# A decoder layer on one core: banks of the second-round rows, order of weight sums and scans, the small tile's rounding, the sharing of the tail, and the halves of the result

## The chip, the cores and the metric

One core of a Trainium2 chip runs the whole layer. The metric is device microseconds of one launch. Engines are named TensorE (PE, with its weight loads PEld), VectorE (DVE), ScalarE (ACT), GpSimd (POOL) and SyncE (SP, which issues all DMAs).

## The reference

```python
x = x + scan_block(layernorm(x))             # x: 8 x 100 x 512 fp32
#   g, v, d = h @ Wg.T + bg, h @ Wv.T + bv, h @ Wd.T + bd
#   xs = sigmoid(g) * tanh(v);  a = 0.001 + 0.998 * sigmoid(d)
#   s_t = a_t * s_(t-1) + xs_t               along the 100 rows of each item
x = x + cross_attention(layernorm(x), ctx)   # ctx: 8 x 722 x 512; one mask for all items
#   softmax(q k' / sqrt(512) + mask) v,  with q, k, v = linear maps of 512 to 512
x = x + ffn(layernorm(x))                    # 512 -> 2048 -> 512
#   weights: round(w / mean|w|) clipped to -1..1;  activations: int8 by the row's maximum
#   down(silu(gate(x)) * up(x)), the hidden row rounded again by its own maximum
```

## The kernel before, in words

The 800 rows (8 items of 100) lie in seven tiles, six of 128 rows and one "small" tile of 32 (`SMALL` = 3); its 32 rows are kept four times, in four groups of partitions. `NT` = 7, `KD` = 4 chunks of 512 columns, `KI` = 16 chunks and `NC` = 4 quarters of the 2048 hidden columns. Each engine has its instruction list written out by hand; nothing is planned by a program, and the engines meet through semaphores. fp32 products are made of three rounded parts (`mm3`, lines 595 to 597: hi and lo of each side); ScalarE makes the hi parts, VectorE or GpSimd subtracts for the lo parts.

**Scan stage (to about 93 us).** For each of eight column blocks `j`, `sru` makes three gate products of twelve matmuls, ScalarE takes tanh (line 1019), VectorE runs the recurrence (`sru_scan`, lines 1292 to 1317) and TensorE transposes it back (`turn_scan`, line 657) into bank 6 or 7, from where `add_scan` (line 1330) adds it to `x1`. Beside it the feed-forward weights come in: ScalarE sums absolute values (line 1030), TensorE adds these over partitions (`weight_total`, line 678), VectorE makes the scale (`weight_scale`) and rounds (lines 1350, 1352). `weight_total(0)` stands in block 3 ahead of its second gate, `weight_total(1)` in block 5. At the end of the stage the second layer norm's rows are turned (`turn_rows`, line 605, into bank 6 or 7), copied by ScalarE (line 993) and VectorE (line 1275), and multiplied by the merged query-key matrix (`q_rows`).

**Attention and feed-forward (from about 99 us).** For item `b`: `scores` (two halves of the 722 columns), softmax, `turn_p` (transposes of the probabilities), `p_hi` and `p_lo`, `pv`, `scale_y`, `turn_y`, `y_hi`, `y_lo`, and `xv` for a tile. Items 0 to 2 use whole fp32 products, later ones `mm3`; for these GpSimd subtracts the context's lo parts, `cols_lo` (line 541) and `rows_lo` (line 548). `both(b, f)` is the loop body that sets item `b` beside feed-forward tile `f = b - 2`: layer norm and int16 rounding on VectorE (`ln3_stats`, `ln3_quant`), `turn_q3` (line 809), `gate_up` (line 827), `hidden` (lines 1532, 1537, 1582: tanh part times gate, times up, maximum), rounding (line 1630), `turn_hid` (line 875), `copy_hid` (line 1149), `down` (line 885), `result` (line 1651), and a store. For the small tile VectorE rounds at line 1576 and TensorE turns it at line 846, ahead of `xv`.

**Tail.** For tiles 5 and 6 the up products of five quarters (`BY_POOL`) go to GpSimd (line 585): ScalarE copies the up bank (`copy_up`, line 1135), VectorE multiplies the gate (`last_gate`, line 1590) and takes the maximum (`last_max`). VectorE rounds the first half of a hidden row (line 1636), ScalarE the second (line 1142). What orders a bank's reuse is a wait on the last reader, as in these lines:

```python
elif j >= 2 * KD - 2:
    pe.wait_ge(hT_ready, NT + 2 + e % 2)       # turn_scan of the last two blocks
...
pe.wait_ge(x1_ready, KD + 2)                   # before the first turn_rows of round two
turn_rows(NT)
...
pe.wait_ge(*((PT_hi_ready, 3 * b) if b <= WHOLE else (PT_ready, 3 * (b - WHOLE))))   # scores, b > 0
```

Of the kernel before, what the change touches and what calls it, by code (L numbers as in the profile page):

```python
# [21 lines left out]
def decoder_layer(nc, x, ctx_rows, ctx_cols, mask, WgT, bg, WvT, bv, WdT, bd, Wq, Wk, WxvT,  # L22
# [34 lines left out]
    TOTAL_AT = {3: 0, 5: 1}  # L57
# [4 lines left out]
    with ExitStack() as ctx:  # L62
# [145 lines left out]
        h3T = r_raw.at("h3T", [P, KD, P], BF16)  # L208
# [86 lines left out]
        ctx_ready = sem("ctx_ready")  # L295
        s_mm = [sem(f"s_mm{i}") for i in range(2)]
# [37 lines left out]
        hidT_ready = sem("hidT_ready")  # L334
        part_mm = sem("part_mm")
# [5 lines left out]
        LN3 = 9  # L341
        HQ = NC + 4
# [4 lines left out]
        BY_POOL = [(NT - 2, 2), (NT - 2, 3), (NT - 1, 0), (NT - 1, 1), (NT - 1, 2)]  # L347
# [33 lines left out]

        def turned(n):

            w = ROWS[n % NT]
            return bank[6 + n % 2][:, 0:KD * w].rearrange("p (k s) -> p k s", k=KD)
# [27 lines left out]
        def p_bank(b, i):  # L413

            return bank[2 + i] if b == 1 else bank[i]
# [11 lines left out]
        def _(sp):  # L427
# [78 lines left out]
            for par in range(2):  # L506
                sp.wait_ge(stored[par], 16 * ((NT + 1 - par) // 2 + 1))
# [3 lines left out]
        def _(pool):  # L511
# [32 lines left out]
            def rows_lo(b, par, parts=(0, 1, 2)):  # L544
                for n in parts:
                    r, j0, j1 = ROW_PARTS[n]
# [42 lines left out]
        def _(pe):  # L589
# [9 lines left out]
            def turn_rows(n):  # L599

                bk = bank[6 + n % 2]
# [19 lines left out]
            def sru(j, i0=0, i1=3, k0=0, k1=KD):  # L621

                h, e = divmod(j, KD)
                for i in range(i0, i1):
# [10 lines left out]
                    if i == 2 and j in TOTAL_AT:  # L635
                        pe.wait_ge(wstep, 3 * TOTAL_AT[j] + 1)
# [6 lines left out]
            def turn_scan(j):  # L643
# [6 lines left out]
                elif j >= 2 * KD - 2:  # L650
                    pe.wait_ge(hT_ready, NT + 2 + e % 2)
# [8 lines left out]
            def q_rows(h, t0, t1):  # L660
# [3 lines left out]
                for t in range(t0, t1):  # L664
# [4 lines left out]
                    for k in range(KD):  # L669
                        mm = mm3(bank[2 * h + t][:, 0:HALF[h]], M_hi[:, k, cols_of(t)], M_lo[:, k, cols_of(t)],  # L670
                                 hT_hi[h][:, k, :], hT_lo[h][:, k, :], k == 0, k == KD - 1)
                    mm.then_inc(q_mm, 1)
# [19 lines left out]
            for j in range(2 * KD - 1):  # L692
# [26 lines left out]
            q_rows(0, 0, 1)  # L719
            turn_scan(2 * KD - 1)  # L720
            q_rows(0, 1, KD)

            def scores(b, hf, k0=0, k1=KD):
# [11 lines left out]
                elif k0 == 0 and hf == 0 and b > 0:  # L735
# [1090 lines left out]
```

## Time and profile before

| | |
|---|---|
| median of 3 runs | 303.35 us (301.45 to 304.02) |
| the profiled execution | 304.07 us, span 302.0 us |
| busy: TensorE, its weight loads | 276.5 us (92%), 200.8 us (66%) |
| busy: VectorE, ScalarE, GpSimd | 216.2 us (72%), 147.8 us (49%), 100.3 us (33%) |
| moved by DMA | 46.58 MB, mean 154 GB/s |

The profile is of one execution. A row of time begins with the start in us from the span's start and the duration; "x4" means that several instructions are merged in one row; in square brackets stands how long the engine had been idle and what ended that. The duration of a matmul's row includes the time until its last column is out, so that starts, not durations, give the pace.

### The profile page before, as it was taken

How to read it: one execution, taken by the hardware profiler on the slowest of the kernel's cores; microseconds unless marked ns; L12 is line 12 of the kernel's file. 1: busy time of each engine (PE TensorE's matmuls, PEld its weight loads, DVE VectorE, ACT ScalarE, POOL GpSimd, SP SyncE). 2: the span in 40 equal slices, each digit the busy share in tenths (PEclk: the TensorE clock that was granted, in tenths of full speed). 3: DMA queues.
4: the chain of work that ended last, by engine and by line, in shares of the span. 5: the costliest groups of instructions: out<-in, count | busy, mean ns of one | idle time of the engine just before them, and what ended most of it. 6: DMA issues, size and time to landing. Idle time of an engine off the chain costs nothing.

```text
span 302.0 us, 4088 instructions
## 1 busy us (share of the span) xinstructions
PE 276.5 (92%) x1463; PEld 200.8 (66%) x1474; DVE 216.2 (72%) x467; ACT 147.8 (49%) x230; POOL 100.3 (33%) x73
## 2 busy tenths in 40 slices
PE   7999998999698999988988999999997699999984
PEld 7679997999598596545547557648756447653441
DVE  2667796968748599513579888788778787729980
ACT  1466399720556332325244954654743734515562
POOL 1107550003001000004314684494395580900620
PEclk9999997999799999999999999999999999999999
DMA  6999980077009983537453044442548000000001
GB/s 248 391 377 418 324 332 4 1 269 289 0 7 371 327 271 147 181 114 256 136 191 105 0 135 151 146 135 103 191 135 268 26 11 0 0 36 1 0 3 71
DMA packets 23267, 46.58 MB, mean 154 GB/s; under 512 B 1338, under 2 KB 9530, under 8 KB 22222
## 3 DMA queue, kind: packets, MB, share of 16 engines
q1 hardware_dynamic: 23246, 46.31, 44.8%
q8 instruction: 12, 0.20, 0.3%
q14 instruction: 9, 0.07, 0.1%
HBM read 44.66 MB, written 1.64 MB: 153 GB/s over the span
## 4 chain that ended last, share of the span: by engine, by line
PE 64%; DVE 22%; issue 5%; ACT 4%; POOL 4%; DVEq 0%; POOLq 0%; ACTq 0%
PE bank L827 9%; PE bank L595 8%; PE bank L597 7%; PE bank L596 7%; PE bank L885 6%; PE bank L776 5%; PE psS L744 4%; PE psS L595 3%; PE psS L596 3%; PE psS L597 3%; PE bank L682 2%; DVE scanT L1310 2%; DVE hst L1268 2%; PE bank L605 2%; DVE hqi L1576 1%
## 5 line engine op out<-in xcount | busy, mean ns | idle before, releaser
L541 POOL TENSOR_TENSOR ctxT_lo<-ctxT_raw,ctxT_hi 128x1448 fp32r<-128x1448 f32 (+1 forms) x10 | 32.9, 3289 | 54.2 <-ACT ctxT_hi L1070 54.2
L548 POOL TENSOR_TENSOR ctx_lo<-ctx_raw,ctx_hi 128x1536 fp32r<-128x1536 f32 (+2 forms) x15 | 35.5, 2394 | 13.1 <-ACT ctx_hi L1077 13.1
L1125 ACT ACTIVATE tt<-bank,col 128x512 f32<-128x512 f32 x23 | 15.8, 687 | 23.7 <-PE bank L827 19.7
L595 PE MATMUL bank<-hT_hi,w_lo 128*128 128x384 f32 (+1 forms) x64 | 23.9, 374 | 0.0
L597 PE MATMUL bank<-hT_hi,w_hi 128*128 128x384 f32 (+1 forms) x64 | 23.0, 359 | 0.0
L596 PE MATMUL bank<-hT_lo,w_hi 128*128 128x384 f32 (+1 forms) x64 | 23.0, 359 | 0.0
L885 PE MATMUL bank<-w_down,hidT 128*128 128x512 bf16 x91 | 21.0, 379 | 2.2 <-ACT hidT L1149 2.0
L827 PE MATMUL bank<-w_gate,h3T 128*128 128x512 bf16 x83 | 21.9, 379 | 1.1 <-DVE h3T L1524 0.8
L827 PE MATMUL bank<-w_up,h3T 128*128 128x512 bf16 x87 | 22.5, 379 | 0.1
L526 POOL TENSOR_SCALAR veps<-mv 128x3 f32<-128x3 f32 (+1 forms) x4 | 2.1, 518 | 59.2 <-DVE mv L1261 59.2
L534 POOL TENSOR_TENSOR w_lo<-w_raw,w_hi 128x512 fp32r<-128x512 f32 x9 | 12.7, 1437 | 18.0 <-ACT w_hi L1008 18.0
L1070 ACT ACTIVATE ctxT_hi<-ctxT_raw 128x1448 fp32r<-128x1448 f32 (+1 forms) x10 | 14.1, 1409 | 8.1 <-DMA ctxT_raw<-in_ctx_cols 8.1
L1275 DVE TENSOR_TENSOR hT_lo<-bank,hT_hi 128x512 fp32r<-128x512 f32 (+1 forms) x14 | 8.8, 631 | 13.0 <-ACT hT_hi L993 12.8
L595 PE MATMUL psS<-ctxT_hi,qs_lo 128*100 128x362 f32 (+1 forms) x40 | 14.5, 363 | 3.2 <-issue 2.1
L885 PEld LDWEIGHTS bank<-w_down,hidT 128*128 128x128 bf16 x96 | 8.9, 98 | 11.8 <-ACT hidT L1149 1.7
L1109 ACT ACTIVATE ys<-bank,col 100x512 f32<-100x512 f32 x8 | 5.5, 683 | 22.4 <-PE bank L597 15.4
L827 PEld LDWEIGHTS bank<-w_gate,h3T 128*128 128x128 bf16 x88 | 8.3, 97 | 11.2 <-issue 1.4
L827 PEld LDWEIGHTS bank<-w_up,h3T 128*128 128x128 bf16 x88 | 8.6, 98 | 10.4
L1532 DVE SCALAR_TENSOR_TENSOR hid<-tt,bank 128x512 f32<-128x512 f32 x18 | 12.3, 682 | 4.0 <-ACT tt L1125 4.0
L1077 ACT ACTIVATE ctx_hi<-ctx_raw 128x1536 fp32r<-128x1536 f32 (+2 forms) x15 | 14.9, 1061 | 0.0
L1149 ACT ACTIVATE hidT<-bank 128x1024 bf16<-128x1024 int16 x12 | 12.1, 1023 | 4.5 <-PE bank L875 4.5
L1445 DVE TENSOR_TENSOR yT_lo<-bank,yT_hi 128x400 fp32r<-128x400 f32 (+6 forms) x14 | 5.9, 418 | 11.3 <-ACT yT_hi L1116 11.3
(233 smaller groups left out, 762.0 us busy)
## 6 DMA issues: line engine op xcount, KB each, us to landing
ctx_raw<-in_ctx_rows SPq DMA_DIRECT2D x7, 1280.0 KB
ctxT_raw<-in_ctx_cols SPq DMA_DIRECT2D x7, 724.0 KB, 4.7
ctxT_raw<-in_ctx_cols SPq DMA_DIRECT2D x7, 720.0 KB, 8.6
raw<-in_w_gateT SPq DMA_DIRECT2D x1, 4096.0 KB, 20.7
raw<-in_w_downT SPq DMA_DIRECT2D x1, 4096.0 KB, 14.9
w_down<-in_w_upT SPq DMA_DIRECT2D x2, 1024.0 KB, 20.6
raw_rest<-in_w_upT SPq DMA_DIRECT2D x2, 1024.0 KB, 23.4
x<-in_x SPq DMA_DIRECT2D x2, 768.0 KB, 8.0
```

Source lines behind the costliest of these rows:

```text
L534: pool.tensor_tensor(w_lo[:, i, :, cols_of(e)], w_raw[:, i, :, cols_of(e)], as_f32(w_hi[:, i, :, cols_of(e)]), ALU.subtract).then_inc(w_re ...
L541: pool.tensor_tensor(ctxT_lo[:, :, t0:t1], ctxT_raw[:, :, t0:t1], as_f32(ctxT_hi[:, :, t0:t1]), ALU.subtract).then_inc(ctxT_ready[hf], 1)
L548: pool.tensor_tensor(ctx_lo[par][0:r, j0:j1, :], ctx_raw[par][0:r, j0:j1, :], as_f32(ctx_hi[0:r, j0:j1, :]), ALU.subtract).then_inc(ctx_re ...
L595: pe.matmul(dst, w_lo, x_hi, start=start, stop=False)
L596: pe.matmul(dst, w_hi, x_lo, start=False, stop=False)
L597: return pe.matmul(dst, w_hi, x_hi, start=False, stop=stop)
L776: mm = pe.matmul(psY[0:S, :], PT_whole[0:r, j, :], ctx_whole[b][0:r, j, :], start=(j == 0), stop=(j == TT - 1))
L827: mm = pe.matmul(gu_bank(f, c)[i][0:n, :], h3T[:, k, 0:n], w[:, k, c * 512:(c + 1) * 512], start=(k == 0), stop=(k == KD - 1))
L885: mm = pe.matmul(to[0:n, :], hidT[:, i, 0:n], w_down[:, i, :], start=(i == 0), stop=(i == KI - 1))
L1070: act.activation(ctxT_hi[:, :, t0:t1], ctxT_raw[:, :, t0:t1], ACT.Copy).then_inc(ctxT_hi_ready[hf], 1)
L1077: act.activation(ctx_hi[0:r, j0:j1, :], ctx_raw[b % 2][0:r, j0:j1, :], ACT.Copy).then_inc(ctx_hi_ready, 1)
L1125: act.activation(tt[c % 2][:, :], gu_bank(f, c)[0], ACT.Tanh, scale=sg[par]).then_inc(t_ready, NC if f == SMALL else 1)
```

## The change

- `turn_rows` of round two goes to the other one of banks 6 and 7 (`turn_bank`); its first wait is for one addition fewer; the transposed scans of the last two blocks wait for the lo parts in the opposite order.
- `weight_total(0)` moves behind the second gate of block 3, and the two first transposed scans behind it; `weight_scale(0)` moves behind `sru_scan(2)`; `add_scan(5)` moves ahead of a weight rounding; `weight_abs(2, 1)` moves behind the last tanh; half a query tile moves ahead of the last transposed scan.
- Item 2's transposed probabilities go to banks 2 and 3; the row transposes are interleaved with scores chunk by chunk; one scores chunk moves ahead of `pv(1)`; `turn_q3(0)` moves ahead of the last part of `pv(2)`; `turn_hid(0, 0)` and the small tile's transposes move into the next `both`, behind `turn_p`.
- The small tile is rounded by ScalarE (`round_small`); the last row part of item 5 (`LAST_PART`) is subtracted by VectorE; the group-sum constants (`sel`) are made later.
- In the tail all four up products of tile 5 go to GpSimd, `turn_q3(last)` goes into the middle of a gate product, the first halves of the turned hidden rows are copied in two pieces, the last half by VectorE, and the last product, its result and its store are made in two column halves. `h3T` has two buffers.

```diff
-        h3T = r_raw.at("h3T", [P, KD, P], BF16)
+        h3T = [r_raw.at(f"h3T{i}", [P, KD, P], BF16) for i in range(2)]
-        BY_POOL = [(NT - 2, 2), (NT - 2, 3), (NT - 1, 0), (NT - 1, 1), (NT - 1, 2)]
+        BY_POOL = [(NT - 2, 0), (NT - 2, 1), (NT - 2, 2), (NT - 2, 3), (NT - 1, 0), (NT - 1, 1), (NT - 1, 2)]
+        LAST_PART = (SMALL + 2, 2)
+        def turn_bank(n):
+            return bank[6 + (n + n // NT) % 2]
-            return bank[2 + i] if b == 1 else bank[i]
+            return bank[2 + i] if b in (1, 2) else bank[i]
...
# SyncE: store
+                if f == NT - 1:
+                    for half in range(2):
+                        over = slice(half * D // 2, (half + 1) * D // 2)
+                        sp.wait_ge(res_ready, f + half + 1)
+                        sp.dma_start(out.rearrange("b s d -> (b s) d")[START[f]:START[f + 1], over],
+                                     res[f % 2][0:ROWS[f], over]).then_inc(stored[f % 2], 16)
+                    return
...
# TensorE: scan stage
-                    pe.wait_ge(hT_ready, NT + 2 + e % 2)
+                    pe.wait_ge(hT_ready, NT + 3 - e % 2)
...
                 if j == 3:
+                    sru(j, 1, 2)
+                    pe.wait_ge(tanh_ready, 3 * (j - 2) + 3)
+                    weight_total(0)
                     turn_scan(0)
                     turn_scan(1)
-                if j in TOTAL_AT:
-                    pe.wait_ge(tanh_ready, 3 * (j - 2) + 3)
-                    weight_total(TOTAL_AT[j])
-                sru(j, 1, 3)
+                    sru(j, 2, 3)
+                else:
+                    if j == 5:
+                        pe.wait_ge(tanh_ready, 3 * (j - 2) + 3)
+                        weight_total(1)
+                    sru(j, 1, 3)
...
-            pe.wait_ge(x1_ready, KD + 2)
+            pe.wait_ge(x1_ready, KD + 1)
             turn_rows(NT)
             sru(2 * KD - 1, 0, 1)
+            pe.wait_ge(x1_ready, KD + 2)
             turn_rows(NT + 1)
...
             q_rows(0, 0, 1)
+            q_rows(0, 1, 2, 0, KD // 2)
             turn_scan(2 * KD - 1)
-            q_rows(0, 1, KD)
+            q_rows(0, 1, 2, KD // 2, KD)
+            q_rows(0, 2, KD)
...
# TensorE: items 1 to 3
             turn_p(1)
+            scores(2, 1, 0, 1)
             pv(1)
-            scores(2, 1, 0, KD // 2)
+            scores(2, 1, 1, KD // 2)
...
-            pv(2)
+            pv(2, (0, 1))
             turn_q3(0, False)
+            pv(2, (2,))
             gate_up(0, 0)
...
# TensorE: the last product
+            def down_last(to):
+                n = ROWS[NT - 1]
+                for half in range(2):
+                    over = slice(half * D // 2, (half + 1) * D // 2)
+                    for i in range(KI):
+                        if half == 0 and i == KI // 2:
+                            pe.wait_ge(hidT_ready_v, 1)
+                        elif half == 0 and i in HID_PARTS:
+                            pe.wait_ge(hidT_ready, 2 * (NT - 2) + 3 + HID_PARTS.index(i) + 1)
+                        mm = pe.matmul(to[half][0:n, over], hidT[:, i, 0:n], w_down[:, i, over], start=(i == 0), stop=(i == KI - 1))
+                    mm.then_inc(down_mm, 1)
...
-            for c in range(NC):
+            for c in range(NC - 1):
                 gate_up(f, c)
-            turn_q3(last, False)
+            gate_up(f, NC - 1, lambda: turn_q3(last, False))
...
# ScalarE: both(b, f)
+                if b == WHOLE:
+                    copy_hid(f - 1, 0, bank[3])
                 if f - 1 == SMALL:
+                    copy_hid_small(bank[3])
                     copy_part(bank[5])
...
+                if f == SMALL:
+                    scale_y(b)
+                    round_small()
+                    y_hi(b)
+                    cols_hi(b + 2, 0)
+                    softmax(b + 1)
+                    return
...
+            def round_small():
+                act.wait_ge(hsc_ready, SMALL + 1)
+                act.wait_ge(hid_turned, 2 * SMALL)
+                act.activation(hqi[:, 0:512], hid[:, 0:512], ACT.Copy, scale=hsc).then_inc(hqi_ready, 1)
...
# VectorE: both(b, f)
                 if f == SMALL:
+                    r, j0, j1 = ROW_PARTS[LAST_PART[1]]
+                    dve.wait_ge(ctx_hi_ready, 3 * (b - WHOLE) + 3)
+                    dve.tensor_tensor(ctx_lo[b % 2][0:r, j0:j1, :], ctx_raw[b % 2][0:r, j0:j1, :], as_f32(ctx_hi[0:r, j0:j1, :]),
+                                      ALU.subtract).then_inc(ctx_ready_v, 1)
                     hidden_small(f)
                     quant_small(f, f % 2)
...
# VectorE: tail
-            hidden(f, 0)
-            hidden(f, 1, maxima=False)
-            ln3_quant(last, last % 2)
+            last_gate(f, 0)
+            ln3_norm(last, last % 2)
+            last_gate(f, 1)
+            ln3_round(last, last % 2)
             copy_q3(last)
...
-            result(last)
+            dve.wait_ge(hid_turned, 2 * last + 2)
+            dve.wait_ge(down_mm, last)
+            dve.tensor_scalar(hidT[:, KI // 2:KI, 0:n], psTi[:, 0:KI // 2 * n].rearrange("p (k s) -> p k s", s=n), 1.0, None,
+                              ALU.mult).then_inc(hidT_ready_v, 1)
...
+            for half in range(2):
+                over = slice(half * D // 2, (half + 1) * D // 2)
+                dve.wait_ge(down_mm, last + half + 1)
+                dve.scalar_tensor_tensor(res[last % 2][0:n, over], (bank[5], bank[2])[half][0:n, over], fo[last % 2][0:n, :],
+                                         x2[last % 2][0:n, over], ALU.mult, ALU.add).then_inc(res_ready, 1)
```

## Rows read from the trace of the kernel before

**Rows 1.** The page, parts 1 and 2: busy time by engine; granted clock in 40 slices.
```profile
PE 276.5 (92%) x1463; PEld 200.8 (66%) x1474; DVE 216.2 (72%) x467; ACT 147.8 (49%) x230; POOL 100.3 (33%) x73
...
PEclk9999997999799999999999999999999999999999
```

**Rows 2.** Order of time, 45 to 54 us: start, duration, engine, line, operation [idle before].
```profile
47.18 0.21 ACT L1030 ACTIVATION_READ_ACCUMULATOR w_gate<-raw 128x1 f32 x1
...
47.48 0.36 PE L678 MATMUL bank<-wsum,ones 128*128 128x4 f32 x2 [1.37 <-issue]
...
48.33 0.52 PE L595 MATMUL bank<-hT_hi,w_lo 128*128 128x384 f32 x1
...
51.21 0.52 PE L595 MATMUL bank<-hT_hi,w_lo 128*128 128x384 f32 x1
...
51.97 0.33 PE L595 MATMUL bank<-hT_hi,w_lo 128*128 128x384 f32 x1
...
53.18 0.33 PE L596 MATMUL bank<-hT_lo,w_hi 128*128 128x384 f32 x1
```

**Rows 3.** Order of time, 75 to 93 us, TensorE and VectorE.
```profile
77.69 0.69 DVE L1352 TENSOR_SCALAR w_up<-w_up 128x2048 bf16<-128x2048 int16 x1
...
79.04 1.11 PE L605 MATMUL bank<-ident,hst 128*128 128x128 f32 x4 [2.92 <-DVE x L1330]
...
81.88 0.59 DVE L1292 SCALAR_TENSOR_TENSOR tg<-tg,tv 128x416 f32<-128x416 f32 x1
...
84.16 0.25 DVE L1317 TENSOR_SCALAR scanT<-scanT 128x96 f32<-128x96 f32 x1
...
85.59 0.69 DVE L1275 TENSOR_TENSOR hT_lo<-bank,hT_hi 128x512 fp32r<-128x512 f32 x1 [1.18 <-ACT hT_hi L993]
...
92.27 0.66 PE L657 MATMUL bank<-ident,scanT 128*128 128x128 f32 x4 [0.78 <-DVE scanT L1317]
```

**Rows 4.** Order of time, 130 to 153 us, TensorE.
```profile
139.26 0.47 PE L595 MATMUL bank<-wx_hi,yT_lo 128*128 128x512 f32 x1 [0.17 <-DVE yT_lo L1445]
...
143.70 0.38 PE L595 MATMUL psS<-ctxT_hi,qs_lo 128*100 128x362 f32 x1 [0.92 <-issue]
...
152.10 0.81 PE L827 MATMUL bank<-w_gate,h3T 128*128 128x512 bf16 x3 [0.82 <-DVE h3T L1524]
```

**Rows 5.** Order of time, 215 to 232 us, GpSimd, VectorE and TensorE.
```profile
217.02 5.85 POOL L548 TENSOR_TENSOR ctx_lo<-ctx_raw,ctx_hi 128x1536 fp32r<-128x1536 f32 x2 [1.02 <-ACT ctx_hi L1077]
...
222.06 0.69 DVE L1545 SCALAR_TENSOR_TENSOR hid<-tt,bank 128x512 f32<-128x512 f32 x1 [1.12 <-ACT tt L1125]
...
224.12 6.52 POOL L541 TENSOR_TENSOR ctxT_lo<-ctxT_raw,ctxT_hi 128x1440 fp32r<-128x1440 f32 x2
...
226.50 4.42 DVE L1576 TENSOR_SCALAR hqi<-hid,col 128x512 int16<-128x512 f32 x1
...
227.44 0.41 PE L595 MATMUL psS<-ctxT_hi,qs_lo 128*100 128x360 f32 x1 [1.13 <-POOL ctxT_lo L541]
...
230.98 0.40 PE L846 MATMUL bank<-ident_b,hqi 128*128 128x128 bf16 x4 [0.96 <-DVE hqi L1576]
```

**Rows 6.** Order of time, 31 to 45 us, VectorE's scan of the first two blocks.
```profile
33.53 1.79 DVE L1310 TENSOR_TENSOR_SCAN scanT<-td,tg 128x384 f32<-128x384 f32 x1
...
42.98 0.96 DVE L1310 TENSOR_TENSOR_SCAN scanT<-td,tg 128x384 f32<-128x384 f32 x1
```

**Rows 7.** Order of time, 272 to 302 us, VectorE, GpSimd, ScalarE and TensorE.
```profile
275.89 0.69 DVE L1537 TENSOR_TENSOR hid<-hid,bank 128x512 f32<-128x512 f32 x1
...
287.52 1.72 POOL L585 TENSOR_TENSOR hid_last<-hid_last,ups 128x512 f32<-128x512 f32 x1 [0.68 <-DVE hid_last L1590]
...
288.89 1.94 ACT L1149 ACTIVATE hidT<-bank 128x1024 bf16<-128x1024 int16 x2 [0.46 <-PE bank L875]
...
295.39 3.40 PE L885 MATMUL bank<-w_down,hidT 128*128 128x512 bf16 x15 [0.90 <-ACT hidT L1149]
...
298.83 0.75 DVE L1651 SCALAR_TENSOR_TENSOR res<-bank,col,x 128x512 f32<-128x512 f32 x1 [4.44 <-PE bank L885]
```

More of the change, by code:

```diff
@@ L599, in turn_rows @@
             def turn_rows(n):
-                bk = bank[6 + n % 2]
+                bk = turn_bank(n)
                 w = ROWS[n % NT]
@@ L668, in q_rows @@
                         pe.wait_ge(q_ready, KD)
-                    for k in range(KD):
+                    for k in range(k0, k1):
                         mm = mm3(bank[2 * h + t][:, 0:HALF[h]], M_hi[:, k, cols_of(t)], M_lo[:, k, cols_of(t)],
                                  hT_hi[h][:, k, :], hT_lo[h][:, k, :], k == 0, k == KD - 1)
-                    mm.then_inc(q_mm, 1)
+                    if k1 == KD:
+                        mm.then_inc(q_mm, 1)
             def weight_total(m):
@@ L817, in gate_up @@
                     pe.wait_ge(h3T_ready, f + 1)
-                if c >= 2 and not last:
+                if c >= 2 and f < NT - 2:
                     pe.wait_ge(hid_ready, NC * f + c - 1)
+                elif c >= 2 and not last:
+                    pe.wait_ge(pg_ready, NC * f + c - 1)
+                    pe.wait_ge(up_copied, c - 1)
                 if c >= 1 and last:
                     pe.wait_ge(pg_ready, NC * f + c - 2)
-                    pe.wait_ge(up_copied, c)
+                    pe.wait_ge(up_copied, c + 2)
                 for i, (w, done) in enumerate(((w_gate, gate_mm), (w_up, up_mm))):
@@ L826, in gate_up @@
                     for k in range(KD):
-                        mm = pe.matmul(gu_bank(f, c)[i][0:n, :], h3T[:, k, 0:n], w[:, k, c * 512:(c + 1) * 512],
+                        if halfway is not None and i == 1 and k == KD // 2:
+                            halfway()
+                        mm = pe.matmul(gu_bank(f, c)[i][0:n, :], h3T[f % 2][:, k, 0:n], w[:, k, c * 512:(c + 1) * 512],
                                        start=(k == 0), stop=(k == KD - 1))
@@ L911, in both @@
                 scores(b + 1, 1, KD // 2, KD)
-                if f == SMALL:
-                    turn_hid_small(bank[3])
-                else:
+                if f != SMALL:
                     turn_hid(f, 0, bank[3])
                 xv(b - 1)
+            n = NT + SMALL
             scores(0, 0, 0, KD - 1)
-            for n in (NT + SMALL, NT + SMALL + 1):
-                pe.wait_ge(x1_ready, 2 * KD)
-                turn_rows(n)
+            pe.wait_ge(x1_ready, 2 * KD)
+            turn_rows(n)
             scores(0, 0, KD - 1, KD)
-            for n in (NT + SMALL + 2, NT + SMALL + 3):
-                pe.wait_ge(hT_ready, n - 1)
-                turn_rows(n)
-            scores(0, 1)
+            turn_rows(n + 1)
+            scores(0, 1, 0, 1)
+            pe.wait_ge(hT_ready, n + 1)
+            turn_rows(n + 2)
+            scores(0, 1, 1, 2)
+            pe.wait_ge(hT_ready, n + 2)
+            turn_rows(n + 3)
+            scores(0, 1, 2, KD)
             q_rows(1, 0, KD // 2)
@@ L955, in _ @@
             xv(1)
-            turn_hid(0, 0, bank[3])
             for b in range(3, B - 1):
@@ L1148, in copy_hid @@
                     act.wait_ge(down_mm, f)
-                act.activation(hidT[:, half * KI // 2:(half + 1) * KI // 2, 0:n],
-                               at.bitcast(I16)[:, 0:KI // 2 * n].rearrange("p (k s) -> p k s", s=n),
-                               ACT.Copy).then_inc(hidT_ready, 1)
+                k0, pieces = half * KI // 2, 2 if f >= NT - 2 and half == 0 else 1
+                w = KI // 2 // pieces
+                for i in range(pieces):
+                    act.activation(hidT[:, k0 + i * w:k0 + (i + 1) * w, 0:n],
+                                   at.bitcast(I16)[:, i * w * n:(i + 1) * w * n].rearrange("p (k s) -> p k s", s=n),
+                                   ACT.Copy).then_inc(hidT_ready, 1)
+            def round_small():
+                act.wait_ge(hsc_ready, SMALL + 1)
+                act.wait_ge(hid_turned, 2 * SMALL)
+                act.activation(hqi[:, 0:512], hid[:, 0:512], ACT.Copy, scale=hsc).then_inc(hqi_ready, 1)
             def copy_hid_small(at):
@@ L1228, in _ @@
             softmax(3)
-            copy_hid(0, 0, bank[3])
             for b in range(3, B - 1):
@@ L1236, in _ @@
             y_hi(b)
-            tanh_gate(f, 0, f % 2)
-            tanh_gate(f, 1, f % 2)
-            for c in range(2, NC):
+            for c in range(NC):
                 tanh_gate(f, c, f % 2)
-                copy_up(c - 2)
+                copy_up(c)
             for c in range(NC):
@@ L1244, in _ @@
                 if c < NC - 1:
[L1245 removed]
+                    copy_up(NC + c)
             round_second(f, hid)
[L1247 removed]
+            copy_hid(f, 0, psY)
             copy_hid(f, 1, psT)
@@ L1250, in _ @@
             copy_hid(last, 0, bank[3])
-            copy_hid(last, 1, psT)
         @block.vector
```

116 lines of the change are left out of this document (67 added, 49 removed).

## The prediction

> **What bounds the kernel now.** First the page's engine totals: TensorE is busy for 276.5 of the 302.0 us [rows 1], so everything outside it is worth at most 25.5 us, plus what its work loses to a lower clock. Then the line of the granted clock under it: of 40 slices of 7.55 us two, the seventh and the eleventh, stand at 7 tenths, the others at 9 or more [rows 1]. Last the order of time around each idle stretch of TensorE, because an idle stretch of an engine this full goes straight into the end. The profiled execution took 304.07 us (302.0 of span, 2.07 around it), 0.72 above the median of 303.35. The sum below is made against 304.07.
>
> **Weight sum put behind a gate of the scan stage (45 to 53.5 us).** TensorE stands 1.37 us until the sum of absolute weights can start at 47.48; ScalarE's last partial sum lands at 47.39 [rows 2]. Right after that idle the clock is at its lower level, 1.2 GHz: ten matmuls start 0.32 us apart from 48.33 to 51.21; from 51.97 to 53.18 eight start 0.173 apart [rows 2]. The change runs twelve more matmuls (12 x 0.173 = 2.1 us) before the sum, and moves the two scan transposes behind it. The twelve end near 47.0, so some 0.4 us of waiting for ScalarE is left: 1.37 - 0.4 = 1.0. The transposes' own small wait for VectorE, 0.3, goes too. If the clock stays up, the ten steps give back 10 x (0.32 - 0.173) = 1.5 more, which I count, as the remaining wait is a third of the one that preceded the fall. **2.8 us**; ends 1.0 (clock falls anyway) and 3.2. VectorE's scale step moves behind its scan, which now need not wait for it; nothing queued there gets later. ScalarE's order there is unchanged.
>
> **Second-round rows in other banks (75 to 93 us).** TensorE stands 2.92 us, for VectorE to empty the bank that it has itself just filled; VectorE first rounds weights until 78.38 [rows 3]. With the other bank the transpose waits for an addition that is long done: the 2.92 go, and so does the fall of the clock that follows (the eleventh slice; 7 tenths of 7.55 us is at most 2.3 lost, and I take 1.6, as the first fall's steps give). But a new wait comes. The first transposed scan must now wait for the last of the three row tiles of this group, not the second. That chain, on the old times: rounding, now behind the moved addition, ends at 79.1; VectorE takes 0.7 for the first tile's rest, 0.5 for normalising, then the scan (81.88 to 84.41 is 2.5 [rows 3]) to 82.8; ScalarE does tanh, copy, tanh, copy, where one pair kept VectorE waiting 1.18 [rows 3], so some 2.2 to 85.0; VectorE's rest of 0.69 [rows 3] ends at 85.7. TensorE, unstopped, is there at 84.0 and waits 1.7. Then transposes 0.35, a query tile (twelve matmuls, 2.1) and the half tile that the change puts ahead (six, 1.04): the second transposed scan starts at 89.2, where it was 92.27 after an idle of 0.78 [rows 3]. VectorE's last scan ends at 88.2, so that wait is covered. 92.27 - 89.2 = 3.1, and 1.04 of query work that came after is already done: **4.1 us**; ends 2.4 (clock falls in the new wait) and 5.8 (no new wait). The second partial sum of the last weight matrix moves on ScalarE from before the tanh to behind it; the sum that reads it comes after the row transposes and scores, so nothing waits.
>
> **First score tiles, other banks for the third item (101 to 153 us).** The third item's transposes go to banks that the next scores don't use, so the 0.92 us before them go [rows 4]; the q3 transposes slip in before the last context chunk, which covers the 0.82 us for VectorE's copy [rows 4]: **1.7 us**, ends 0.9 and 1.9. Moving a score chunk ahead of the second item's product fills the short idle ahead of it, but I count nothing: the first output product, at 139.26, already waits 0.17 for VectorE at the end of a chain that starts from that product's end [rows 4], and the moved chunk only leaves more idle there. The interleaved row transposes at 101 us and the moved int16 transposes at 165 us I also count at nothing, since VectorE's rest of the last tile, and its rounding, come last there: 0 to 0.5 together. The group-sum constants (two short VectorE operations) move to a wait behind the weight rounding.
>
> **The small tile (217 to 241 us).** VectorE's rounding of 128x512 takes 4.42 us, and ends just after GpSimd's two subtractions that run from 224.12 to 230.64 [rows 5]. TensorE pays 0.96 for it, and 1.13 for the first of those subtractions [rows 5]. The change gives the rounding to ScalarE (bounds 0.4, VectorE's share without the hold, and 0.97, ScalarE's copy of 1024 columns [rows 7]; I take 0.6, and ScalarE has it done before the transposed output needs it), moves its transposes into the next item's wait, and hands GpSimd's last part (82x512) to VectorE. What TensorE then waits for next is GpSimd's column part (222.87 + 0.6 for VectorE's turn + 6.52 / 2 = 226.7 [rows 5]), so 0.7 of the 1.13 go; 0.96 and the 0.4 of transposes [rows 5] go whole: **2.0 us**, ends -0.9 and 2.7. Both ends hang on when VectorE's part gets through. It reads two operands in the same memory that GpSimd reads, and at 33.53 a VectorE scan with two such operands took 1.79 beside GpSimd, against 0.96 with GpSimd idle at 42.98 [rows 6]. Here GpSimd's instruction in progress ends at 222.87 [rows 5]; VectorE gets in there, or loses to the next one too, as the 4.42 row did at 227.4. I take the first, since the scan was held for 0.8, less than one instruction of GpSimd. ScalarE's two copies of the small tile now stand ahead of the next item's row copies; that is hidden by tile 4's gate and up products, which TensorE does before it reads those rows, and would cost the copies' own 1.2 without them.
>
> On the SBUF part the Trainium skill, page "SBUF — State Buffer", section "Who interferes with whom", says that a VectorE instruction with two SBUF inputs contends with GpSimd's reads, and that whoever holds the shared port keeps it for the whole instruction. The trace agrees (1.79 against 0.96). By it the edit would cost what the first rival below gives.
>
> **The tail (272 us to the end).** On VectorE the up products of tile 5's first two quarters (0.69 each [rows 7]) leave the way of the last tile's normalising: its int16 rows, transposes and first matmuls come 1.3 earlier. GpSimd takes them; its seven products, the longest of the trace 1.72 [rows 7], end by about 288.5, before VectorE's maxima reach them. At the very end half-tile copies of 0.97 (two in 1.94 [rows 7]) become quarters, so the last product starts 0.5 earlier, and the closing 0.75 on VectorE [rows 7] is 0.4 for a half: 0.35. The last product becomes 32 matmuls of 256 columns for 16 of 512: the same 3.4 us [rows 7] if a step goes with its columns, twice that if not; the rows above go with columns (0.173 for 384, 3.40 / 15 = 0.22 for 512), so I take no change. SP issues two stores for one; the first is hidden, the second is like the old. **2.1 us**; ends -1.3 and 2.8.
>
> Sum: 2.8 + 4.1 + 1.7 + 2.0 + 2.1 = 12.7; 304.07 - 12.7 = 291.4, or 290.7 on the median's footing. With the 0 to 0.5 left out I say **290.5 us**.
>
> **Rivals.**
> 1. *GpSimd keeps VectorE out* until its column part ends at 226.2. For: the 4.42 row lost at such an edge [rows 5]; against: the scan at 33.53 was held for 0.8 only [rows 6]. The subtraction ends at 226.7; the small tile's chain, 4.4 from its first product at 222.06 to the rounding at 226.50 [rows 5], ends at 231.1; ScalarE's rounding, output copies and column copy line up behind it, and the softmax that the next item needs ends at 234.7. The 2.0 become -0.9: 290.5 + 2.9 = 293.4.
> 2. *The clock falls all the same*, in what idle is left at 47 and at 84 us. Each fall costs 1.5 to 1.7 by the rows; both: 290.5 + 3.2 = 293.7. For: an idle of 1.37 was enough once; against: TensorE also stood 1.13 and 0.96 us within 4 us around 229 [rows 5], and the clock line has no fall there [rows 1].
> 3. *The idle only moves*: VectorE, which rounds and multiplies nearly without a pause from 152 us on, sets the pace, and what is won before 152 (8.6) comes back as waits for it. For: it ended the waits at 152.10 and 230.98 [rows 4, 5]. Against: its chain starts from TensorE's products and so starts earlier as well. 290.5 + 8.6 = 299.1.
> 4. *Slower*: in the tail GpSimd's seven products become the path. The first can start near 274.6 (a quarter, 1.3, ahead of the old up product at 275.89 [rows 7]), so they end at 274.6 + 7p, and have to be in by about 289. To undo 12.7 and reach 1% above the median, p must pass (14.4 + 12.7 + 3) / 7 = 4.3 us; at 4.5 the end is 290.5 + 17 = 307.5. For: they stand in one row, each waiting for ScalarE and VectorE; against: the longest in the trace is 1.72 [rows 7].
>
> **How the numbers follow.** Forecast 0.56, rivals 0.17, 0.15, 0.10 and 0.02. A change within 1% (3 us) can't be told from none. Forecast and the first two rivals are all faster than that; the third straddles 300.3, and I give 0.06 of it to faster and 0.04 to the same. So 0.94, 0.04, 0.02. The forecast's own range is 287.5 (no new wait at 84, GpSimd out of the way) to 292.5. The range reaches up over rivals 1 and 2, alone and together (296.6), and leaves out 3 and 4: 287.5 to 296.5.
>
> **What would show it.** No idle before the row transposes near 76 us; one of some 1.7 before the transposed scan that follows; granted clock full in both stretches; no wait before the scores of the fourth item or its first gate product; ScalarE's 128x512 rounding under 0.7, VectorE's 82x512 subtraction ending just past GpSimd's second part; the last tile's first gate matmul 1.3 earlier after the last output product. I am wrong if TensorE's busy time rises by over 2 us, if a wait for VectorE of over 2 us appears after 152 us, or if the last product's steps don't halve.

## The result, and the profile after

The changed kernel takes **291.95 us** (median of four runs, 291.9 to 292.35), the kernel before in the same comparison 303.69 (301.45 to 304.81): ratio **0.9643, 95% interval 0.9603 to 0.9684**. The profiled execution took 291.95, with a span of 289.9, 12.1 less than before. One thing is needed to read the numbers below: the kernel before lies at 301.1 to 301.8 us in some runs (mean granted clock 0.993 to 0.999) and at 303.4 to 304.8 in others (0.983 to 0.989), its profiled execution of 304.07 among the latter, so that its median moves between 301.6 and 303.7 from comparison to comparison, and the change gains some 9.5 us against the first and 12 against the second.

The page of the changed kernel, busy time of TensorE and the granted clock [rows 1]:

```profile
PE 274.0 (95%) x1490; PEld 198.6 (69%) x1490; DVE 218.6 (75%) x467; ACT 148.4 (51%) x234; POOL 101.5 (35%) x74
...
PEclk9999999999999999999999999999999999999999
```

No slice is at 7 tenths any more, and TensorE's idle time has gone from 25.5 us to 15.9. Where it came from is read by setting the start of the same matmul in the two traces side by side:

| point, same matmul in both | before | after | gained so far | in this stretch | predicted |
|---|---|---|---|---|---|
| first gate product of the scan stage | 21.98 | 21.79 | 0.19 | 0.2 | - |
| transposed scan behind the weight sum's stretch | 68.03 | 64.78 | 3.25 | 3.1 | 2.8 |
| first score product | 99.01 | 91.47 | 7.54 | 4.3 | 4.1 |
| first output product | 139.26 | 131.61 | 7.65 | 0.1 | 0 to 0.5 |
| transposed context output of the third item | 153.60 | 144.11 | 9.49 | 1.8 | 1.7 |
| second tile's first gate product | 172.79 | 163.92 | 8.87 | **-0.6** | 0 |
| small tile: transposes of the next softmax | 234.21 | 223.39 | 10.82 | 2.0 | } 2.0 |
| next tile's int16 transposes | 240.03 | 230.76 | 9.27 | **-1.6** | } |
| end of the span | 302.0 | 289.9 | 12.1 | 2.8 | 2.1 |

Four of the stretches came out within 0.3 of their terms, and so did the first part of the small tile's. Two gave time back that the prediction did not know of, the second of them inside the small tile's own term, and the tail gave 0.7 more. The 0.2 ahead of the first point can't be put down to the change: the start of a span differs by more than that between executions, as said below. The order of time of the changed kernel at the first two places (start, duration, engine, line, operation, idle before) [rows 2, 3]:

```profile
47.28 0.35 PE L699 MATMUL bank<-wsum,ones 128*128 128x4 f32 x2 [0.51 <-issue]
...
48.37 0.34 PE L615 MATMUL bank<-hT_lo,w_hi 128*128 128x384 f32 x1
48.55 0.33 PE L616 MATMUL bank<-hT_hi,w_hi 128*128 128x384 f32 x1
...
72.82 0.66 PE L624 MATMUL bank<-ident,hst 128*128 128x128 f32 x4
...
81.39 0.69 DVE L1349 TENSOR_TENSOR hT_lo<-bank,hT_hi 128x512 fp32r<-128x512 f32 x1 [0.29 <-ACT hT_hi L1055]
...
82.22 0.63 PE L677 MATMUL bank<-ident,scanT 128*128 128x128 f32 x4 [1.05 <-DVE hT_lo L1349]
```

The wait for the weight sum is 0.51 (0.4 predicted), with steps of 0.17 right behind it; the row transposes at 72.82 wait for nothing, and the new wait for the third row tile is 1.05 (1.7 predicted).

Now the two places that gave back. Near 142 us, GpSimd, VectorE and TensorE:

```profile
141.67 3.24 POOL L558 TENSOR_TENSOR ctxT_lo<-ctxT_raw,ctxT_hi 128x1440 fp32r<-128x1440 f32 x1 [4.38 <-ACT ctxT_hi L1132]
...
142.48 2.86 DVE L1506 TENSOR_TENSOR qs_lo<-qT,qs_hi 128x400 fp32r<-128x400 f32 x1
145.27 0.68 DVE L1615 SCALAR_TENSOR_TENSOR hid<-tt,bank 128x512 f32<-128x512 f32 x1
...
146.72 1.04 PE L867 MATMUL bank<-w_gate,h3T 128*128 128x512 bf16 x4 [0.37 <-DVE hid L1620]
```

GpSimd's subtraction and VectorE's `qs_lo` before the change:

```profile
149.21 3.24 POOL L541 TENSOR_TENSOR ctxT_lo<-ctxT_raw,ctxT_hi 128x1440 fp32r<-128x1440 f32 x1 [4.26 <-ACT ctxT_hi L1070]
...
152.10 0.78 DVE L1431 TENSOR_TENSOR qs_lo<-qT,qs_hi 128x400 fp32r<-128x400 f32 x1
```

And around the small tile, 208 to 231 us [rows 5]:

```profile
208.16 5.86 POOL L567 TENSOR_TENSOR ctx_lo<-ctx_raw,ctx_hi 128x1536 fp32r<-128x1536 f32 x2 [1.01 <-ACT ctx_hi L1139]
...
211.99 2.57 DVE L1751 TENSOR_TENSOR ctx_lo<-ctx_raw,ctx_hi 82x512 fp32r<-82x512 f32 x1
...
213.97 3.76 POOL L558 TENSOR_TENSOR ctxT_lo<-ctxT_raw,ctxT_hi 128x1440 fp32r<-128x1440 f32 x1
...
217.78 0.41 PE L614 MATMUL psS<-ctxT_hi,qs_lo 128*100 128x360 f32 x1 [0.33 <-POOL ctxT_lo L558]
...
218.92 0.72 ACT L1222 ACTIVATE hqi<-hid,col 128x512 int16<-128x512 f32 x1 [0.74 <-DVE col L1653]
...
221.47 3.32 POOL L558 TENSOR_TENSOR ctxT_lo<-ctxT_raw,ctxT_hi 128x1448 fp32r<-128x1448 f32 x1 [3.75 <-ACT ctxT_hi L1132]
221.56 3.67 DVE L1506 TENSOR_TENSOR qs_lo<-qT,qs_hi 128x400 fp32r<-128x400 f32 x1
...
223.16 0.39 PE L616 MATMUL bank<-wx_hi,yT_hi 128*128 128x512 f32 x1
...
225.15 0.68 DVE L1553 TENSOR_TENSOR x<-bank,x 128x512 f32<-128x512 f32 x1
...
230.76 0.40 PE L844 MATMUL bank<-ident_b,q3i 128*128 128x128 bf16 x4 [1.29 <-DVE q3i L1593]
```

In both, VectorE's subtraction `qs_lo` (the query rows' rest, two operands in SBUF) starts beside a column subtraction of GpSimd and ends 0.43 after it. The change does not touch this instruction. Before, its five executions took 0.57 to 0.78 us; now two of five take 2.86 and 3.67 (the row of all five, before and after: least, median and longest time in ns, first and last start):

```profile
L1431 DVE TENSOR_TENSOR qs_lo<-qT,qs_hi x5: 566/567/777, 131.3 to 232.2; 128x400 fp32r<-128x400 f32 x5
```

```profile
L1506 DVE TENSOR_TENSOR qs_lo<-qT,qs_hi x5: 565/576/3665, 123.7 to 221.6; 128x400 fp32r<-128x400 f32 x5
```

Behind the first stand the hidden products of the first tile, behind the second the addition that makes the next tile's rows: its product ends at 223.55, the addition starts at 225.15, **1.55** after it could have (before, 0.04 after the product's end):

```profile
234.41 0.69 DVE L1478 TENSOR_TENSOR x<-bank,x 128x512 f32<-128x512 f32 x1 [1.65 <-PE bank L597]
```

The tail [rows 7]:

```profile
268.87 0.39 PE L844 MATMUL bank<-ident_b,q3i 128*128 128x128 bf16 x4
...
276.35 2.51 POOL L604 TENSOR_TENSOR hid_last<-hid_last,ups 128x512 f32<-128x512 f32 x2 [2.24 <-DVE hid_last L1670]
...
278.14 0.62 PE L915 MATMUL bank<-ident_b,hqi 128*128 128x128 bf16 x8 [0.84 <-ACT hqi L1204]
...
283.58 3.65 PE L941 MATMUL bank<-w_down,hidT 128*128 128x256 bf16 x32 [0.33 <-ACT hidT L1214]
...
287.27 0.48 DVE L1877 SCALAR_TENSOR_TENSOR res<-bank,col,x 128x256 f32<-128x256 f32 x1 [1.15 <-PE bank L941]
```

The int16 transposes stand 1.3 us nearer to the last output product than before (7.64 after its end, now 6.33) and cost no wait; GpSimd's products take 1.27 each and end at 278.86; the 32 half-width matmuls take 3.65 in all.

### The profile page after: what moved, and what is told of

Same layout as the page of the kernel before. It is cut to its first block and busy times, and to the rows that moved or that the text cites. A ratio compares the mean times of both kernels' runs of the same rounds, so it can differ in the third digit from the quotient of the medians.

```text
span 289.9 us, 4143 instructions
## 1 busy us (share of the span) xinstructions
PE 274.0 (95%) x1490; PEld 198.6 (69%) x1490; DVE 218.6 (75%) x467; ACT 148.4 (51%) x234; POOL 101.5 (35%) x74
## 5 line engine op out<-in xcount | busy, mean ns | idle before, releaser
L567 POOL TENSOR_TENSOR ctx_lo<-ctx_raw,ctx_hi 128x1536 fp32r<-128x1536 f32 (+2 forms) x14 | 34.2, 2468 | 12.5 <-ACT ctx_hi L1139 12.5
L867 PE MATMUL bank<-w_gate,h3T 128*128 128x512 bf16 x88 | 22.6, 379 | 0.4 <-DVE hid L1620 0.4
L614 PE MATMUL bank<-hT_hi,w_lo 128*128 128x384 f32 (+1 forms) x64 | 22.5, 352 | 0.0
L616 PE MATMUL bank<-hT_hi,w_hi 128*128 128x384 f32 (+1 forms) x64 | 22.0, 344 | 0.0
L615 PE MATMUL bank<-hT_lo,w_hi 128*128 128x384 f32 (+1 forms) x64 | 21.9, 342 | 0.0
L927 PE MATMUL bank<-w_down,hidT 128*128 128x512 bf16 x80 | 18.4, 379 | 0.8 <-ACT hidT L1214 0.8
L551 POOL TENSOR_TENSOR w_lo<-w_raw,w_hi 128x512 fp32r<-128x512 f32 x9 | 12.7, 1436 | 17.8 <-ACT w_hi L1070 17.8
L927 PEld LDWEIGHTS bank<-w_down,hidT 128*128 128x128 bf16 x80 | 7.5, 98 | 9.1 <-issue 1.2
L1333 DVE BATCH_NORM_STATS2 stats<-x 128x6 f32<-128x512 f32 (+1 forms) x14 | 9.3, 666 | 5.5 <-DMA x<-in_x 5.4
L615 PE MATMUL psS<-ctxT_lo,qs_hi 128*100 128x362 f32 (+1 forms) x40 | 13.1, 327 | 0.0
```

Of the source, the lines that this page charges most:

```text
L551: pool.tensor_tensor(w_lo[:, i, :, cols_of(e)], w_raw[:, i, :, cols_of(e)], as_f32(w_hi[:, i, :, cols_of(e)]), ALU.subtract).then_inc(w_re ...
L567: pool.tensor_tensor(ctx_lo[par][0:r, j0:j1, :], ctx_raw[par][0:r, j0:j1, :], as_f32(ctx_hi[0:r, j0:j1, :]), ALU.subtract).then_inc(ctx_re ...
L614: pe.matmul(dst, w_lo, x_hi, start=start, stop=False)
L615: pe.matmul(dst, w_hi, x_lo, start=False, stop=False)
L616: return pe.matmul(dst, w_hi, x_hi, start=False, stop=stop)
L867: mm = pe.matmul(gu_bank(f, c)[i][0:n, :], h3T[f % 2][:, k, 0:n], w[:, k, c * 512:(c + 1) * 512], start=(k == 0), stop=(k == KD - 1))
```

## The experiments

Two theories stood against each other for the time given back. One: GpSimd holds `qs_lo` (it can't go on until GpSimd's instruction ends), and what VectorE has behind it is what TensorE then waits for. The other: the waits have other ends, and would stay. The first 8 us of a span differ by up to 1.2 between the twelve traces (the first product of two weights starts at 7.3 to 8.5), so single stretches are compared besides the medians. Each kernel is the changed one with the edit shown; ratios are to the kernel before. Not undone by themselves were the third item's banks, the up products that went to GpSimd and the moved int16 transposes: for these the table's stretches stand alone.

**Both subtractions moved.**

```diff
             ln3_quant(0, 0)
+            q_lo(4)
             copy_q3(0)
             softmax_max(3, 0)
-            q_lo(4)
...
                     quant_small(f, f % 2)
+                    q_lo(b + 2)
...
-                if b < B - 2:
+                if b < B - 2 and f != SMALL:
                     q_lo(b + 2)
```

> The changed kernel with two VectorE instructions moved in its queue, nothing else: the subtraction that makes qs_lo runs ahead of the first int16 copy (141 us) and, for the small tile, right after the small tile's scale (219 us). In the trace of the change it took 2.86 us at 142.48 and 3.67 at 221.56 for 0.57 elsewhere, and ended right after GpSimd's column subtraction beside it. Theory (GpSimd holds it, and what VectorE has behind it is what TensorE then waits for): both run in 0.57; the addition of the context output starts right after its product, 1.55 earlier, and up to 0.85 comes back between 142 and 158 us: 289.5 us against 291.95, ratio to the kernel before 0.953. Rival (something else ends those waits, ScalarE's copies or the products themselves): the subtraction is short, but TensorE's waits stay: 291.5 to 292.3, ratio 0.960 to 0.966.

Measured: 290.19 (289.03 to 290.47), ratio 0.9593 (0.9535 to 0.965). The subtraction's row, and in the order of time the places behind the second one:

```profile
L1506 DVE TENSOR_TENSOR qs_lo<-qT,qs_hi x5: 551/565/576, 122.9 to 217.5; 128x400 fp32r<-128x400 f32 x5
```

```profile
222.17 0.69 DVE L1553 TENSOR_TENSOR x<-bank,x 128x512 f32<-128x512 f32 x1 [1.91 <-PE bank L616]
...
227.79 0.40 PE L844 MATMUL bank<-ident_b,q3i 128*128 128x128 bf16 x4 [1.08 <-DVE q3i L1593]
```

All five now take 0.55 to 0.58, the addition waits for its product again, and set against the changed kernel the stretch from 144 to 164 us is 0.61 shorter and the one from 223 to 231 is 1.55: what was given back. The median fell by 1.8, somewhat less than the 2.2 of the stretches and than the 2.45 expected. The hold is shown, and the other traces bear it out: in the twelve there are 16 executions of `qs_lo` that start beside a column subtraction of GpSimd, between 0.1 and 2.9 us into it, and each ends 0.43 or 0.44 after it.

**Only the second moved.** (The second and third part of the diff above.)

> Only the second of the two moves (small tile, 219 us). Theory: 1.55 us less than the change, 290.4, ratio 0.956; the wait of 0.37 before the gate product near 147 us and that of 0.76 near 158 stay. Rival as for both moves: 291.5 to 292.3.

Measured: 290.42 (289.96 to 291.29), ratio 0.9611 (0.9554 to 0.9668). The stretch at 223 us is 1.54 shorter, and the wait before the gate product near 147 us is still there (0.6).

**The old banks for the second-round rows.**

```diff
-            return bank[6 + (n + n // NT) % 2]
+            return bank[6 + n % 2]
...
-            pe.wait_ge(x1_ready, KD + 1)
+            pe.wait_ge(x1_ready, KD + 2)
             turn_rows(NT)
```

(With it go back the waits of the transposed scans and the place of the scan's addition.)

> The changed kernel with the second-round rows back in the old banks, with the old waits and the old place of the scan's addition; the half query tile stays ahead of the last transposed scan. The step as predicted (4.1 us in all, of which the moved half tile 1.0): TensorE waits about 2.9 again near 73 us, the granted clock falls after it, and the time is 3 to 4.3 above the change: 295.0 to 296.3. If the clock stays up after such a wait, 1.6 less of it comes back: 293.4 to 294.7. If the stretch was limited by what comes later, under 1: 292.5.

Measured: 296.45 (293.83 to 297.04), ratio 0.979 (0.972 to 0.9861). The row transposes in the order of time, and the stretch behind them (its length; busy us and count of TensorE, its weight loads, VectorE, ScalarE and GpSimd; the granted clock):

```profile
75.98 1.12 PE L624 MATMUL bank<-ident,hst 128*128 128x128 f32 x4 [2.92 <-DVE x L1403]
```

```profile
76.00:78.00 2.00, 2.00 (x8) 1.95 (x9) 0.23 (x1) 0.86 (x2) 0.00 (x0) 0.50 0.00 0
```

The wait of 2.92 is back to the hundredth, and the clock falls to 0.50, which is 1.2 GHz, behind it. Of the four runs three, with clocks of 0.988 to 0.994, took 296.2 to 297.0; the fourth, with 1.000, took 293.83. So by the medians 4.5 comes back, a little over the 3 to 4.3 expected, and 1.9 in the run at full clock, which is the plain wait (2.92 for 1.05). The stretch itself gives less than 4.5: in the profiled execution 3.1 is lost from the transposed scan ahead of it (72.22 in the changed kernel) to the first score product, as the 4.1 leave when the half tile stays moved. The rest of that execution's 4.7 lies elsewhere: 0.2 ahead of the stretch, 0.8 in short waits near 120 us, 0.4 since `qs_lo` is held for 3.20, not 2.86, and 0.3 in a second fall of the clock, behind two waits at the small tile (1.14 and 1.30):

```profile
234.00:236.00 2.00, 1.76 (x10) 1.23 (x9) 1.68 (x7) 1.70 (x2) 2.00 (x1) 0.52 0.00 0
```

**The weight sum in its old place.**

```diff
                 if j == 3:
-                    sru(j, 1, 2)
-                    pe.wait_ge(tanh_ready, 3 * (j - 2) + 3)
-                    weight_total(0)
                     turn_scan(0)
                     turn_scan(1)
-                    sru(j, 2, 3)
...
+                if j in (3, 5):
+                    pe.wait_ge(tanh_ready, 3 * (j - 2) + 3)
+                    weight_total(j // 2 - 1)
+                sru(j, 1, 3)
```

(VectorE's scale step goes back with it.)

> The changed kernel with the weight sum, the two transposed scans and the weight's scale step back in their old places. The step as predicted: TensorE waits 1.4 for ScalarE's last partial sum, the granted clock falls after it for some ten matmuls (0.32 us apart for 0.173), and 2.8 to 3.0 come back: 294.8. Rival, the clock does not fall for that wait in this kernel: 1.3 come back, 293.3.

Measured: 295.08 (292.76 to 295.47), ratio 0.9738 (0.966 to 0.9816).

```profile
47.30 0.35 PE L699 MATMUL bank<-wsum,ones 128*128 128x4 f32 x2 [1.38 <-issue]
...
48.36 0.52 PE L614 MATMUL bank<-hT_hi,w_lo 128*128 128x384 f32 x1
48.68 0.52 PE L615 MATMUL bank<-hT_lo,w_hi 128*128 128x384 f32 x1
```

The 1.38 and the steps of 0.32 are back: 3.1 us by the medians, as the step said. Again the run whose clock stayed at 1.000 took 292.76, 0.8 above the change: the plain wait.

**The small tile's rounding back on VectorE.**

```diff
                 scale_small(f, par)
...
+                dve.tensor_scalar(hqi[:, 0:512], hid[:, 0:512], hsc[:, :], None, ALU.mult).then_inc(hqi_ready, 1)
                 down_scale(f, par)
...
-                    round_small()
```

> The changed kernel with one step undone: the small tile's rounding is VectorE's again, right behind its scale; ScalarE's order is otherwise that of the change. Theory, what won the 0.96 us was not the move of the rounding but that ScalarE's second column copy now stands behind it, so that GpSimd is idle from 217.7 to 221.5 us: VectorE rounds in 0.4 at 219 and nothing changes, 291.9 (291.6 to 292.3). Rival, the reason of the prediction: VectorE's rounding is held again for about 4 us and TensorE pays about 1.0: 292.9.

Measured: 292.0 (291.44 to 292.5), ratio 0.965 (0.9601 to 0.9699): no change.

```profile
218.55 0.49 DVE L1658 TENSOR_SCALAR hqi<-hid,col 128x512 int16<-128x512 f32 x1
```

The rounding that took 4.42 before [rows 5] takes 0.49 on the same engine, because GpSimd is idle then. So the new engine is worth nothing here. What cleared the way is read from GpSimd's row at 221.47 above: it stood idle for 3.75, for ScalarE's second column copy, which the change puts behind the rounding and the copies of the transposed output. No run put that copy back, or the small tile's transposes, which the change moved too; so this is read from the rows and not tried.

**GpSimd's last row part back on GpSimd.**

```diff
-        LAST_PART = (SMALL + 2, 2)
+        LAST_PART = (99, 2)
```

(VectorE's subtraction of that part is dropped with it.)

> The changed kernel with GpSimd's last row part (82x512) given back to GpSimd. The step as predicted: GpSimd's first column part ends some 0.8 later (1.3 more for it, 0.5 less for VectorE's turn), TensorE's wait for it near 217.8 us grows from 0.33 to about 1.1, and 0.8 comes back to the end: 292.7. Rival: the wait for ScalarE's copy that stands behind it takes it up, and the time stays at 291.9.

Measured: 292.74 (292.27 to 293.71), ratio 0.9679 (0.9627 to 0.9731): 0.8 back, with the wait as said. The wait is the better witness: all four runs have mean clocks of 0.993 to 0.994, and in the profiled one a fall of the clock behind the small tile's waits costs 0.3 of its own.

```profile
218.92 0.41 PE L614 MATMUL psS<-ctxT_hi,qs_lo 128*100 128x360 f32 x1 [1.13 <-POOL ctxT_lo L558]
```

**Half copies instead of quarters in the tail.**

```diff
-        HID_PARTS = [0, KI // 4, KI // 2]
+        HID_PARTS = [0, KI // 2]
...
-                k0, pieces = half * KI // 2, 2 if f >= NT - 2 and half == 0 else 1
+                k0, pieces = half * KI // 2, 1
```

> The changed kernel with the first half of the turned hidden rows of the last two tiles copied in one piece, not in two quarters. By the trace of the change: the next-to-last product starts 0.45 later, the last one 0.43 later, since VectorE copies the other half beside it: 292.8. By the prediction, which counted half a copy once: 292.4. If other waits cover it: 291.9.

Measured: 292.99 (292.72 to 293.54), ratio 0.9685 (0.9636 to 0.9734).

```profile
279.92 3.61 PE L927 MATMUL bank<-w_down,hidT 128*128 128x512 bf16 x16 [0.38 <-ACT hidT L1214]
...
285.18 3.00 PE L941 MATMUL bank<-w_down,hidT 128*128 128x256 bf16 x26 [0.76 <-ACT hidT L1214]
```

(The view of the second ends at 288 us, ahead of the last six matmuls.) The two products wait 0.38 and 0.43 longer. The quarters work twice, where the prediction had counted 0.5 once.

**The last product, result and store in one piece.**

```diff
-                for half in range(2):
-                    over = slice(half * D // 2, (half + 1) * D // 2)
+                for half in range(1):
+                    over = slice(0, D)
```

(The same edit at the product, the result and the store.)

> The changed kernel with the last product, its result and its store in one piece again. The matmuls cost the same; the closing VectorE instruction is 0.75 for 0.48, and the last store carries twice the bytes: 0.3 by the instruction alone, 0.55 with a longer store, so 292.2 to 292.5. If 32 matmuls of 256 columns had cost more than 16 of 512, the time would fall below 291.9.

Measured: 292.74 (292.35 to 293.14), ratio 0.9671 (0.9613 to 0.9728). From the product's start to the end of the span it is 6.99 for 6.32. The matmuls take 3.61 for 3.65; the closing instruction starts 0.11 later behind them and takes 0.27 more; the rest lies behind it, 2.48 from its end to the span's for 2.15:

```profile
287.87 0.75 DVE L1877 SCALAR_TENSOR_TENSOR res<-bank,col,x 128x512 f32<-128x512 f32 x1 [3.36 <-PE bank L941]
```

**Two further kernels, from what the rows point to.** The first has both moves of `qs_lo` and copies the first tile's first half in two quarters:

```diff
-                k0, pieces = half * KI // 2, 2 if f >= NT - 2 and half == 0 else 1
+                k0, pieces = half * KI // 2, 2 if (f == 0 or f >= NT - 2) and half == 0 else 1
...
+                    elif f == 0 and i == 0:
+                        pe.wait_ge(hidT_first, 1)
```

> Both moves of the qs_lo subtraction, and the first tile's first half of turned hidden rows copied in two quarters, as the last two tiles' are, so that its last product starts after the first. In the trace with both moves TensorE stands 1.0 there for a copy of 1.03; a quarter takes 0.58: 0.45 less than 290.2, 289.7, if nothing between it and 217 us takes it back (TensorE has no other idle there). If GpSimd's column part at 217 us does, 290.1.

Measured: 289.25 (288.67 to 289.61), ratio 0.9558 (0.9518 to 0.9599). The wait for the copy is 0.55, for 0.97 in the kernel with both moves:

```profile
156.86 3.40 PE L927 MATMUL bank<-w_down,hidT 128*128 128x512 bf16 x15 [0.97 <-ACT hidT L1214]
```

```profile
156.50 3.40 PE L932 MATMUL bank<-w_down,hidT 128*128 128x512 bf16 x15 [0.55 <-ACT hidT L1219]
```

In the traces some 0.4 of it is left at the end, so nothing takes it back. The medians lie 0.94 apart, more than the traces account for, and the two kernels' runs overlap.

The second also brings two of ScalarE's copies forward:

```diff
+            rows_hi(NT + 1)
             sru_tanh(2 * KD - 1, 0, 1)
-            rows_hi(NT + 1)
+            rows_hi(NT + 2)
             sru_tanh(2 * KD - 1, 1, 2)
-            rows_hi(NT + 2)
             sru_tanh(2 * KD - 1, 2, 3)
```

> As the kernel with the quarters, and ScalarE's copies of the second and third row tile of the second group each stand one step earlier, ahead of the tanh that waits for VectorE's scan. In the trace of the change ScalarE is idle from 77.3 to 79.27 and these copies come at 79.78 and 80.75; VectorE's rest of the third ends at 82.08, and TensorE stands 1.05 for it. With them early the rest ends near 81.2, when TensorE is there: 0.8 to 0.9 less, 288.9. If the scan behind it gets late instead, 289.5 to 290.

Measured: **288.77** (287.79 to 289.13), ratio **0.9542 (0.9497 to 0.9586)**, the lowest median of all kernels here. The transposed scan no longer waits:

```profile
79.81 0.69 DVE L1354 TENSOR_TENSOR hT_lo<-bank,hT_hi 128x512 fp32r<-128x512 f32 x1 [0.57 <-ACT hT_hi L1060]
...
80.65 0.63 PE L678 MATMUL bank<-ident,scanT 128*128 128x128 f32 x4
```

It starts 0.83 earlier than in the kernel without this edit, but of the 0.8 to 0.9 expected only 0.5 is left in the median and 0.6 in the span: some of it is lost again before 121 us.

## Why the prediction came out as it did

The forecast, 290.5, was 1.45 under the measured median, and its sum 12.7 against 12.1 in the span. That the total came so close is in part luck, since its parts did not all hold: 2.2 was given back in two places that it did not see, and 1.2 came in beyond the terms of the weight sum, the banks and the tail.

- **Weight sum, 2.8.** Right: 3.1 by the table, 3.1 by the experiment that undid it. The leftover wait was 0.51, and the clock stayed up behind it.
- **Other banks, 4.1.** Right: 4.3, and 3.1 in its stretch when undone with the half tile left in its new place (4.1 less 1.0). The new wait was 1.05, not 1.7: counted on the old times, TensorE got there at 84.4, not 84.0, and the chain ended at 85.3, not 85.7.
- **Third item, 1.7.** Right up to 144 us: 1.8. But what followed was counted at nothing, and 0.6 was given back. The int16 transposes moved forward by 2.1 us more than GpSimd's column subtraction did, and VectorE's `qs_lo`, behind their copy, with them: it had started 2.9 us into that subtraction, near its end, and now starts 0.8 into it.
- **Small tile, 2.0.** This step failed: it gave 0.4. Its own three terms came out nearly as said: VectorE's part got in at the end of GpSimd's instruction (211.99 to 214.56, GpSimd's ended at 214.02), so 0.8 of the 1.13 went, and the transposed output no longer waited for the rounding. What it left out is the sentence on ScalarE: "ScalarE's two copies of the small tile now stand ahead of the next item's row copies" was followed for its own cost alone. The reordering also moved ScalarE's second column copy behind the transposed output, GpSimd's second column subtraction behind that, to 221.47, and so onto `qs_lo`, which before had run with GpSimd idle. That cost 1.55. And the reason given for the 0.96 was wrong: not ScalarE's rounding won it; by the rows it was the same reordering, which leaves GpSimd idle there. (The rounding took 0.72 on ScalarE for the 0.6 counted, and costs nothing on VectorE.)
- **Tail, 2.1.** Right in kind, low in size: 2.8. The earlier gates gave 1.4 (1.3); the quarters 0.4 twice, not 0.5 once; the halves 0.67 by the experiment for 0.35, since the store behind the last instruction is shorter too.

**The rivals.** GpSimd did not keep VectorE's part out: in all ten traces that have it, it ends 0.54 to 0.56 after GpSimd's instruction in progress. That a running instruction holds the other engine does not say who comes next at its end, so the first rival did not follow from it alone. The clock fell in no slice of the changed kernel's profiled execution; one of its four runs has a mean clock of 0.993 and took the median time, 291.95. GpSimd's tail products stayed at 1.27 each. The third, *the idle only moves*, was right in part and for another reason: 2.2 us came back as waits for VectorE, not because VectorE sets the pace, but because one instruction of 0.57 us was held twice.

On that hold the Trainium skill, page "SBUF — State Buffer", section "Who interferes with whom", says that a VectorE instruction with two SBUF inputs contends with a GpSimd instruction that reads SBUF, and that whoever issues first keeps the shared port for the whole instruction. The trace agrees: 2.86 and 3.67 us where GpSimd came first, 0.55 to 0.58 with GpSimd idle. The prediction applied this to the instruction that the change moved, and to no other.

## What to carry to other kernels

When an edit changes the order on one engine, follow what that engine releases on the others, and ask of every instruction of VectorE with two SBUF operands which GpSimd instruction it now runs beside: the one that gets slow need not be in the diff. Roundings with one SBUF operand belong on the list: besides the 4.42 for 0.49 of the small tile, the rounding of 128x2048 takes 1.97 to 2.07 us in these traces where it starts some 2.4 us into a column subtraction of GpSimd, and 1.28 to 1.29 where GpSimd is idle or about to end. Compare the longest and the median time of each repeated instruction before and after; a row of 565/576/3665 ns is found at once. And undo the parts one by one: it showed that one of them, the rounding's new engine, was worth nothing while the rest of the change stands.

## What was not expected of the hardware

- TensorE's clock does not fall behind the same wait in each run: with the wait of 1.38 back, three runs had a mean clock of 0.994 and took 294.9 to 295.5, and one had 1.000 and took 292.76; with the wait of 2.92 back it was three and one as well. The traces show it at the small tile: behind waits of 1.14 and 1.28 to 1.30 us (at 225.4 and 227.8 in the changed kernel) the granted clock fell to 0.50 to 0.52 for some 2 us with the rounding back on VectorE, with the row part back on GpSimd and with the old banks, and stayed at 1.00 in the changed kernel, with the old weight sum and with the half copies. What decides it is open.
- At the end of a GpSimd instruction VectorE's two-operand subtraction got in at 214.0 although GpSimd's next one was there; that one then took 3.76, for 3.24 to 3.34 elsewhere; it is so in all ten traces with that part (3.75 to 3.78). Before, VectorE's rounding, with one SBUF operand, was kept out at such an edge until the next had ended [rows 5]. Why the two differ was not tried.
